# The first stage of a three-layer block: norm by pairs of batches, low parts on GpSimd, three banks for the first keys

## The edit

Four things at the start of the kernel, and the order that goes with them:

- The first norm's variances and normalisation go by pairs of batches instead of by fours, and TensorE's transposes are dealt out among the key projections.
- The first two weight units are loaded by ScalarE's DMA queue (their own semaphore `first_in`); the low parts of the first six units are made by GpSimd (`w_early`) instead of VectorE.
- The first four pairs of keys and values use the banks `Kp`, `PO`, `PO`, `Lp` instead of `Kp` four times.
- Step 0 of the loop is written out: the query projection of step 0 goes before the last two transposes, and the 64 context products are dealt out before and among the first four decays. The loads of the context move ahead of other loads. The loop begins at n = 1.

```diff
-    return 16 * sum(LOADS[v] for v in range(u % SLOTS, u + 1, SLOTS))
+    if u < 2:
+        return 16 * (LOADS[0] + LOADS[1])
+    return 16 * sum(LOADS[v] for v in range(u % SLOTS, u + 1, SLOTS) if v >= 2)
...
     return [i for i, u in enumerate(UNITS) if u[3] == n]
+EARLY = 6
+PAIRS = B // 2
+CONTEXT_PARTS = 6
...
+    def split(u):
+        return (w_early, u + 1) if u < EARLY else (w_ok, u + 1 - EARLY)
+    def arrived(u):
+        return first_in if u < 2 else raw_in[u % SLOTS]
+    def kv_bank(m, pair):
+        return Kp if m >= 2 else ((Kp, PO), (PO, Lp))[m][pair]
+    def fetch(engine, u):
+        kind, k, c, _ = UNITS[u]
+        to = raw[:, u % SLOTS, :]
+        if kind == "kv":
...
     def steps(n, lag):
...
         def load(u):
...
+                sp.wait_ge(*split(u - SLOTS))
+            fetch(sp, u)
+        def load_context(c):
+            sp.dma_start(ctx_sb[:, c, :, :], ctxT[:, c * P:(c + 1) * P, :].rearrange("b p d -> p b d")).then_inc(ctx_in, 16)
...
             if b == HALF - 1:
-                load(0)
-                load(1)
-        load(2)
-        load(3)
+                load(2)
+                load(3)
         sp.dma_start(cst[:, K_COS:K_AB], consts[:, K_COS:K_AB]).then_inc(consts_in, 16)
-        sp.dma_start(dec[:, B - 1, :], consts[:, K_AB:K_ALL]).then_inc(sums_in, 16)
+        sp.dma_start(proj_sb[:, :, :], proj.rearrange("(c p) k -> p c k", p=P)).then_inc(ctx_in, 16)
+        load_context(0)
+        load_context(1)
         load(4)
         load(5)
-        sp.dma_start(proj_sb[:, :, :], proj.rearrange("(c p) k -> p c k", p=P)).then_inc(ctx_in, 16)
-        for c in range(NT):
-            sp.dma_start(ctx_sb[:, c, :, :], ctxT[:, c * P:(c + 1) * P, :].rearrange("b p d -> p b d")).then_inc(ctx_in, 16)
+        sp.dma_start(dec[:, B - 1, :], consts[:, K_AB:K_ALL]).then_inc(sums_in, 16)
+        load_context(2)
+        load_context(3)
         sp.dma_start(cs[:, :], small).then_inc(small_in, 16)
...
             k, b = m // 2, HALF * (m % 2) + 2 * pair + y
+            if m < 2:
+                pe.wait_ge(hT_lo_ok, b + 1)
             if y == 0:
...
                     pe.wait_ge(dec_ok, HALF * (m - 1))
-                if pair == 1 or m == 1:
+                if pair == 1 and m >= 2:
                     pe.wait_ge(v_ok, 2 * m + pair)
-                pe.wait_ge(w_ok, NUMBER["kv", k, 1] + 1)
+                if pair == 0 and m == 1:
+                    pe.wait_ge(v_ok, 2)
+                pe.wait_ge(*split(NUMBER["kv", k, 1]))
             hi, lo = of_token(b)
-            to = Kp[:, y * 2 * D:(y + 1) * 2 * D]
+            to = kv_bank(m, pair)[:, y * 2 * D:(y + 1) * 2 * D]
             for c in range(C):
...
             pe.wait_ge(krope_ok, m + 1)
-            pe.wait_ge(v_ok, min(2 * (m + 1) + 2, 2 * NQ))
+            pe.wait_ge(v_ok, min(2 * (m + 1) + 2, 2 * NQ) if m else 1)
             for y in range(HALF):
...
                 if b == 0:
...
                 pe.wait_ge(lin_ok, n)
+            else:
+                pe.wait_ge(v_ok, 4)
             for i in range(NB):
...
                 if b == 0:
...
-        def context():
+        def context(first, last):
             pe.wait_ge(ctx_in, 16 * (NT + 1))
-            for b in range(B):
+            for b in range(first, last):
                 for c in range(NT):
...
             mm.then_inc(cp_ps, 1)
+        def context_sums():
             pe.wait_ge(ones_ok, 1)
+            pe.wait_ge(v_ok, 3)
             for c in range(NT):
...
         pe.wait_ge(ident_in, 16)
-        for b in range(HALF):
-            transpose_h(b)
-        pe.wait_ge(hT_lo_ok, HALF)
-        for pair in range(2):
-            for y in range(2):
-                project_kv(0, pair, y)
-        for b in range(HALF, B):
-            transpose_h(b)
-        pe.wait_ge(hT_lo_ok, B)
+        transpose_h(0)
+        transpose_h(1)
+        for y in range(2):
+            project_kv(0, 0, y)
+            transpose_h(2 + y)
+        for y in range(2):
+            project_kv(0, 1, y)
+            transpose_h(4 + y)
+        project_q(0, 0)
+        project_q(0, 1)
+        transpose_h(6)
+        transpose_h(7)
         for pair in range(2):
...
                 project_kv(1, pair, y)
-        for n in range(-1, N + 3):
+        transpose_kr(0)
+        context(0, 3)
+        transpose_ks(0)
+        context(3, 4)
+        decays(0, 0)
+        context(4, 5)
+        decays(0, 1)
+        context(5, 6)
+        decays(0, 2)
+        context(6, 7)
+        decays(0, 3)
+        context(7, 8)
+        context_sums()
+        for n in range(1, N + 3):
             w = n % HALF
...
                 scores(n - 1)
-            if n == 0:
-                context()
             if steps(n, 2):
...
             else:
...
         act.preload_act_table_set("natural_log_exp_and_others")
+        fetch(act, 0)
+        fetch(act, 1)
         def rsqrt(g):
-            of = slice(g * HALF, (g + 1) * HALF)
+            of = slice(2 * g, 2 * g + 2)
             act.wait_ge(var_ok, g + 1)
...
             kind, k, c, _ = UNITS[u]
...
                 if k == 1:
-                    act.wait_ge(cp_ps, 1)
+                    act.wait_ge(cp_ps, CONTEXT_PARTS)
                 act.activation(wq_hi[k % 2][:, c, :], source, ACT.Copy).then_inc(hi_ok, 1)
         def copy_kv(m, pair):
-            kv = Kp[:, :].rearrange("p (y a d) -> p y a d", y=2, a=2)
+            kv = kv_bank(m, pair)[:, :].rearrange("p (y a d) -> p y a d", y=2, a=2)
             act.wait_ge(kv_ps, 2 * m + pair + 1)
...
         rsqrt(0)
-        for b in range(HALF):
-            hi_h(b)
         hi(0)
         hi(1)
+        hi_h(0)
+        hi_h(1)
         rsqrt(1)
+        hi(2)
+        hi(3)
+        hi_h(2)
+        rsqrt(2)
+        hi(4)
+        hi_h(3)
         copy_kv(0, 0)
+        hi(5)
+        hi_h(4)
+        rsqrt(3)
+        hi_h(5)
         copy_kv(0, 1)
-        for b in range(HALF, B):
-            hi_h(b)
         gate_abs(0)
         gate_exp(0)
-        hi(2)
+        copy_q(0)
         exp_k(0)
+        hi_h(6)
+        hi_h(7)
         gate_ln(0)
-        hi(3)
-        gate_hi(0)
-        copy_kv(1, 0)
-        hi(4)
-        hi(5)
         act.wait_ge(sums_in, 16)
         act.activation(ab[:, :], dec[:, B - 1, :], ACT.Copy).then_inc(ab_ok, 1)
+        gate_hi(0)
+        exp_q(0)
+        copy_kv(1, 0)
         copy_kv(1, 1)
+        copy_krT(0)
         hi(6)
+        gate_abs(1)
+        gate_exp(1)
+        copy_ksT(0)
         hi(7)
+        exp_dec(0, 0)
         hi(8)
-        for n in range(-1, N + 3):
+        exp_dec(0, 1)
+        exp_k(1)
+        gate_ln(1)
+        exp_dec(0, 2)
+        for u in units_at(0):
+            hi(u)
+        exp_dec(0, 3)
+        act.wait_ge(cp_ps, CONTEXT_PARTS)
+        act.activation(cp[:, :, :, :], Wp[:, :].rearrange("p (b a k) -> p a b k", b=B, a=2), ACT.Copy).then_inc(cp_ok, 1)
+        for n in range(1, N + 3):
             w = n % HALF
...
                 copy_ksT(m_turn)
-            if n == 0:
-                act.wait_ge(cp_ps, 1)
-                act.activation(cp[:, :, :, :], Wp[:, :].rearrange("p (b a k) -> p a b k", b=B, a=2), ACT.Copy).then_inc(cp_ok, 1)
             if n == N:
...
         def variances(g):
-            for b in range(g * HALF, (g + 1) * HALF):
+            for b in range(2 * g, 2 * g + 2):
                 dve.wait_ge(x_in[b], 16)
...
                 dve.bn_aggr(mv[:, b, :], stats[:, b, :]).then_inc(mv_ok, 1)
-            of = slice(g * HALF, (g + 1) * HALF)
-            dve.wait_ge(mv_ok, HALF * g + HALF)
+            of = slice(2 * g, 2 * g + 2)
+            dve.wait_ge(mv_ok, 2 * g + 2)
             dve.tensor_scalar(veps[:, of], mv[:, of, 1], EPS, None, ALU.add).then_inc(var_ok, 1)
         def normalise(g):
-            of = slice(g * HALF, (g + 1) * HALF)
+            of = slice(2 * g, 2 * g + 2)
             dve.wait_ge(std_ok, g + 1)
...
             dve.wait_ge(newton_ok, 4 * g + 4)
-            for b in range(g * HALF, (g + 1) * HALF):
-                if g:
+            for b in range(2 * g, 2 * g + 2):
+                if b >= HALF:
                     dve.wait_ge(hT_ps, b - HALF + 1)
...
         dve.memset(pw[:, :], 0.0).then_inc(pads_ok, 1)
+        dve.memset(ones[:, :], 1.0).then_inc(ones_ok, 1)
         variances(0)
         normalise(0)
-        for b in range(HALF):
-            lo_h(b)
-        lo(0)
-        lo(1)
-        variances(1)
-        normalise(1)
-        for b in range(HALF, B):
-            lo_h(b)
-        dve.memset(ones[:, :], 1.0).then_inc(ones_ok, 1)
+        for g in range(1, PAIRS):
+            variances(g)
+            lo_h(2 * g - 2)
+            lo_h(2 * g - 1)
+            normalise(g)
         softmax_k(0)
-        lo(2)
+        lo_h(B - 2)
+        lo_h(B - 1)
         sum_k(0)
         gate_k(0)
-        lo(3)
-        lo(4)
-        lo(5)
+        max_q(0)
+        recip_q(0)
+        softmax_k(1)
         lo(6)
...
         lo(8)
```

(56 more changed lines are left out.)

## What the kernel has to compute

```python
x = x + attn(layernorm(x), Wq, Wk, Wv, Wo)        # 32 query heads, 8 key heads, D = 128:
                                                  # 0.5 * sliding window + 0.5 * gated linear attention
x = x + xattn(layernorm(x), ctx_4096, ...)        # k, v of a context, projected by proj_k, proj_v to 32 keys
x = x + ffn(layernorm(x), A_w, B_w, Wq_w, keys)   # 64 experts of rank 8, the top 16 gated
```

## Baseline

| what | us |
| --- | --- |
| median of 3 timed runs | 897.99 (894.57 to 898.81) |
| the profiled execution's own time | 894.83 |
| its span in the profile | 893.0 |
| PE busy | 836.5 (94%) |
| DVE, POOL, ACT busy | 652.5, 557.4, 524.5 |

### One profiled run, no edit

How to read it: one execution, slowest core, us unless ns; L and a number is a source line. 1 busy time by engine, 2 the same in 40 slices (tenths; PEclk the granted TensorE clock), 3 DMA queues, 4 the chain that set the end, 5 groups by cost and what they waited for, 6 DMA issues and landing times.

```text
span 893.0 us, 15397 instructions
## 1 busy us (share of the span) xinstructions
PE 836.5 (94%) x4956; PEld 685.7 (77%) x4956; DVE 652.5 (73%) x1276; ACT 524.5 (59%) x1386; POOL 557.4 (62%) x557
## 2 busy tenths in 40 slices
PE   4699999999999999999999999999999976799887
PEld 3688888888888888888888888888878842456555
DVE  7646877678777877686878687867787768777743
ACT  2656566666565656575656566656665524765663
POOL 0456676767675867685858676676776715555451
PEclk9999999999999999999999999999999999999999
DMA  7501011001100110111010101110000000000000
GB/s 248 151 26 48 19 46 45 25 24 36 37 25 24 36 37 25 37 36 36 13 48 24 36 13 48 42 29 27 25 24 25 1 1 1 1 13 13 12 25 36
DMA packets 26783, 31.68 MB, mean 35 GB/s; under 512 B 2624, under 2 KB 15168, under 8 KB 26704
## 3 DMA queue, kind: packets, MB, share of 16 engines
q1 hardware_dynamic: 26704, 30.70, 11.2%
HBM read 28.59 MB, written 2.10 MB: 34 GB/s over the span
## 4 chain that ended last, share of the span: by engine, by line
PE 83%; DVE 6%; ACT 4%; issue 4%; POOL 2%; DMA 1%; SPq 0%; ACTq 0%; DVEq 0%; POOLq 0%
PE bank L570 6%; PE bank L568 6%; PE bank L635 6%; PE bank L569 6%; PE bank L636 6%; PE bank L610 6%; PE bank L625 6%; PE bank L598 6%; PE bank L529 4%; PE bank L531 3%; PE bank L530 3%; PE bank L579 3%; PE bank L587 3%; PE bank L619 3%; PE bank L686 2%
## 5 line engine op out<-in xcount | busy, mean ns | idle before, releaser
L1716 POOL TENSOR_TENSOR qr<-qs,cst 128x512 f32<-128x512 f32 x64 | 83.1, 1298 | 150.1 <-ACT qs L1021 150.1
L568 PE MATMUL bank<-wq_hi,hT_hi 128*128 128x512 f32 x256 | 109.6, 428 | 0.0
L1021 ACT ACTIVATE qs<-bank 128x512 f32<-128x512 f32 x64 | 38.3, 598 | 120.7 <-PE bank L570 120.7
L1029 ACT ACTIVATE eq<-qs,qmx 128x128 f32<-128x128 f32 x256 | 99.7, 398 | 14.0 <-DVE qmx L1391 14.0
L635 PE MATMUL bank<-wo_hi,oF 128*128 128x512 f32 x256 | 104.9, 410 | 0.7 <-ACT oF L1054 0.7
L570 PE MATMUL bank<-wq_hi,hT_lo 128*128 128x512 f32 x256 | 101.0, 394 | 0.0
L636 PE MATMUL bank<-wo_lo,oF 128*128 128x512 f32 x256 | 100.8, 394 | 0.0
L569 PE MATMUL bank<-wq_lo,hT_hi 128*128 128x512 f32 x256 | 99.9, 390 | 0.0
L1391 DVE TENSOR_REDUCE qmx<-qs 128x4 f32<-128x512 f32 x64 | 43.8, 684 | 74.9 <-ACT qs L1021 74.9
L529 PE MATMUL bank<-wkv_hi,hT_hi 128*128 128x256 f32 x256 | 87.2, 341 | 8.2 <-ACT v L970 3.5
L1709 POOL TENSOR_TENSOR qswap<-qs,cst 128x256 f32<-128x256 f32 x128 | 91.7, 738 | 0.0
(11 more groups left out here) (212 smaller groups left out, 2353.4 us busy)
## 6 DMA issues: line engine op xcount, KB each, us to landing
raw<-in_Wq SPq DMA_DIRECT2D x32, 256.0 KB, 2.8
raw<-in_Wo SPq DMA_DIRECT2D x32, 256.0 KB, 2.6
xs<-in_x SPq DMA_DIRECT2D x8, 256.0 KB, 4.4
raw<-in_Wk SPq DMA_DIRECT2D x16, 128.0 KB, 2.3
raw<-in_Wv SPq DMA_DIRECT2D x16, 128.0 KB, 2.7
ctx_sb<-in_ctxT SPq DMA_DIRECT2D x4, 512.0 KB, 6.9
out_x<-fin SPq DMA_DIRECT2D x8, 256.0 KB, 2.0
raw<-in_AT SPq DMA_DIRECT2D x4, 256.0 KB, 2.5
```

What stands on the lines that cost most here:

```text
L568: pe.matmul(Qp[:, :], hi[c], wq_hi[k % 2][:, c, :], start=(c == 0), stop=False)
L1029: op = act.activation(eq[:, g, :], qs[:, g, :], ACT.Exp, bias=qmx[:, g:g + 1], accum_out=qsm[:, g:g + 1])
```

## Timing with the edit

The edit saved 0.88% of the run time.

| | before | after |
| --- | --- | --- |
| median of 8 runs | 898.65 us (894.57 to 901.91) | 890.19 us (887.52 to 893.21) |
| ratio, 95% interval | | 0.9912 (0.9889 to 0.9935) |
| the profiled execution's own time | 894.83 us | 889.0 us |
| span in the profile | 893.0 us | 887.2 us |
| start of the query projection of step 1 | 55.84 us | 49.98 us |

A forecast was written before the change was run, and what follows sets the result against it. In the start TensorE was taken to wait for chains through other engines, and later to be busy nearly without a break. Removing 9.9 us of waits and adding 1.4 gave 8.5 us net: 889.5 us, range 884.5 to 894.5.

The forecast's parts named there:

- what is won in the start stays won: From about 77 us TensorE is busy nearly without a break, loop steps unchanged, so microseconds won before step 1 should last.
- By pairs the chain starts some 3.0 us earlier: First norm: two batches' statistics are done at 5.09 us, the group of four's variance only at 8.06; 3.0 us removed.
- The bank's 3.5 us, in three waits: Key projections: with three banks they no longer wait for copies out of one bank; 3.5 us removed.
- The 2.0 us for the second half's low parts: Wait for four low parts should go, as that half's transposes and norm lie among the first keys; 2.0 us.
- The 1.4 us at the key transposes: Wait between the first two key transposes gets context products to fill it; 1.4 us removed.
- I put that at 1.4 us: Added cost at the start: first weights' low parts from GpSimd, 1.74 us per subtraction, and pairs' new norm hand-overs; 1.4 us.
- The sum: Ahead of step 1: 3.0 + 3.5 + 2.0 + 1.4 = 9.9 us removed, 1.4 added, net 8.5 us.
- the way to the other side: GpSimd's six low parts, 10.4 us, delay key rotation and pairs' hand-overs stop TensorE; about 902 us, chance of slower 0.07.

## Looking back

### Why the prediction was right, and where its terms were not

The forecast was 889.5 us, by 8.5 us won ahead of step 1 and kept to the end; the median after is 890.19, 8.46 us less.

- **That what is won in the start stays won** is shown. From the query projection of step 1 to the end the traces have 837.16 us before and 837.22 us after, and step 1 starts at 49.98 instead of 55.84 us.
- **The main cause** is that TensorE stands still for less time ahead of step 1: 16.4 us after against 21.5 us before; it is also busy for 0.8 us less. What makes it is that the copies of the first keys out of the one bank no longer block TensorE's next work, 3.3 us of waits, and that the context products fill the waits between key transposes and decays, 2.8 us. With the keys in one bank again and nothing else changed, step 1 starts at 56.01 us, behind the kernel before, and the kernel takes 895.17 us; with the context in one piece again, step 1 starts at 65.05 us and the kernel takes 905.82 us. These two prices don't add up, and each is more than that part brought by itself: 2.9 of the 6.0 us and 11.2 of the 15.1 us are TensorE's slower pace in those traces, where the granted clock fell. The new order of TensorE's work, with the query projection of step 0 ahead of the last two transposes, and the moved loads of the context were not undone by themselves.
- **"By pairs the chain starts some 3.0 us earlier"** was mis-sized as a part of the gain: the first transposes start 1.9 us earlier. The step from fours to pairs is worth 2.9 us there (11.23 against 8.29 us, with everything else as after), but the first weights on a second queue delay the batches: with them on SyncE's queue again the transposes start at 7.44 us. And what is won there is given back at the later batches: with the norm by fours, the later batches written ahead of the low parts, step 1 starts at 46.87 us, 3.1 us before the kernel with pairs. It is the place of the later norm that costs: with pairs kept and the norm moved ahead of the low parts, TensorE waits 13.3 us, against 16.4 us after and 15.2 us by fours.
- **The bank's 3.5 us, in three waits,** came out near its size partly by luck. Only two of the three waits, 2.5 us, stand ahead of step 1. The third, 0.98 us at 71.5 us, belongs to the loop, and the kernel after has it too (0.96 us). In its place went a wait of 0.8 us ahead of the first key transposes, which hung on the same bank and which the forecast didn't name: with the keys in one bank again it is back. Together 3.3 us. **The 2.0 us for the second half's low parts** left the waits, as forecast.
- **The 1.4 us at the key transposes** was too small a term. That wait and two more at the decays, 1.4, 0.7 and 1.1 us, shrank to 0.5 us: 2.8 us. The forecast named one of them.
- **"I put that at 1.4 us"**, the cost of GpSimd's low parts and of new hand-overs, is the step that failed most. The low parts of the first weights were not the price: each took 1.25 us instead of 1.74, they were made beside the norm, and the wait ahead of the first keys fell from 2.7 to 1.6 us. The hand-overs were: TensorE waits 1.06, 2.26 and 2.72 us for the norm of the second, third and fourth pair, 6.0 us. Two reasons are shown. The norm of the later pairs stands on VectorE behind low parts that themselves wait for TensorE; moved ahead of them, with pairs kept, the last two waits go, one of 2.2 us for a low part comes, and step 1 starts at 47.55 us. And GpSimd's subtractions hold up the norm's small steps, 1.26 us instead of 0.15; with the low parts on VectorE again TensorE waits a microsecond less and step 1 starts at 48.86 us.
- **The sum** came out smaller in the start than forecast, and its errors in part cancel. By the traces it is 1.9 + 3.3 + 2.0 + 1.1 + 2.8 - 6.0 = 5.1 us of waits and 0.8 us of busy time: 5.9 us, by which step 1 moved, where the forecast had 8.5. That the medians differ by 8.46 us all the same is luck, for the rest has no term in the forecast.
- **The 2.6 us between the 5.9 of the traces and the 8.5 of the medians** go with the granted clock. Four executions of the kernel before are on record with a mean granted clock of 0.994 or more, and took 893.75 to 894.83 us; four of the kernel after, 887.52 to 890.33 us: 5.6 us between their medians. Of 22 executions of before that were measured beside the experiments only 3 were granted that much (median 0.990); of the 8 of after, 4 (median 0.992). Where in the slower executions the clock was low has no trace and stays open, and so does whether the change has a part in it.

Of the way to the other side that was named, one half did not come about: GpSimd's six low parts did not hold up its rotation of the keys, for GpSimd had made the sixth at 23.4 us and then stood idle for 4.2 us until the keys were there. The other half did: the pairs' hand-overs stop TensorE for 6.0 us between keys, longer than the bank had. The other terms brought 11.1 us together, so the gain stayed.

### What to carry to other kernels

Where an engine at the limit waits for chains through others, look first for independent work that can stand between the links and for banks that let the next link start: here that was worth more than an earlier start of the chain. A group cut in half starts its chain earlier, but every half brings a hand-over of its own; put each half's short steps ahead of work that waits for the limiting engine, or the start is paid back at the next link. And a term for "new hand-overs" wants a count: how many there are, and behind what each of them stands in its engine's order. A row that sums up several waits wants the time of each: here one of three stood outside the stretch that the change could touch.

### What the runs showed of the hardware that was not expected

- Steps of two elements on VectorE that read two tiles took 1.20 to 1.26 us instead of 0.15 to 0.16, and ended with the GpSimd instruction beside them. The Trainium skill, "SBUF — State Buffer", section "Who interferes with whom", says that a VectorE instruction with two inputs in SBUF contends with a GpSimd instruction that reads SBUF, for a pair of ports that only one of them can hold. The trace agrees, at about 1.1 us for a step of 0.15 us. A two-element step that reads one tile was held up too, 0.95 us instead of 0.17 for `veps` at 10.25 us after.
- TensorE's clock fell after short waits in the start. With the context in one piece it fell to 0.50 at the end of a wait of 2.26 us, stayed there through 13.75 us of products of 64 columns without a break, and rose again under the 512-column products of step 1. In four other experiments it fell within 1.5 us behind waits of 2.19 to 2.73 us. In the kernel after, waits of 2.26 and 2.72 us left it at 1.00; the length of a wait alone does not tell which it will be.
- In the traces before and after the first key products, 256 columns each, start 0.213 us apart and later ones 0.118 us apart, though the profile gives a granted clock of 1.00 for that stretch too. After, the change comes between 19.1 and 20.0 us. So the row of the granted clock does not show the slower pace at the very start.
